# A cross-attention and LoRA mixture layer on eight cores: row sums from accumulator outputs, squares on ScalarE, four raw pieces of W in the context, loads of W ahead of stores

## The chip, the cores and the metric

The kernel runs on all 8 cores of one Trainium2 chip. The same program runs on each core, each on its own 256 of the 2048 tokens; there is no exchange between cores. The time is that of the slowest core, in microseconds of device time. A core has a TensorE (matmuls into PSUM), a VectorE, a ScalarE, a GpSimd and a sync engine (SP), each with its own queue of instructions in program order; they wait for each other by semaphores. In this kernel all transfers between memory and chip are issued by SP.

## The reference, cut to what matters

```
def fake_quant(x, scale, zp):
    q = clip(round(x / scale + zp), 0.0, 255.0)
    return (q - zp) * scale

x1 = x + tanh(g_xattn) * (fake_quant(layernorm(x)) @ fake_quant(ctx))          # per batch: 1024x2048 @ 2048x2048

y = layernorm(x1)
base = y @ base_W.T                                                            # 2048x2048
probs = softmax(y @ router_W.T)                                                # 8 experts
w = the two largest of probs, scaled to sum 1, zero for the others
inc = einsum('bser,erd->bsd', (y @ lora_A) * w, lora_B)                        # rank 16 for each expert
out = x1 + tanh(g_ffn) * (base + 2.0 * inc)
```

`layernorm` takes away the row's mean and divides by the root of the row's variance plus 1e-5. x, ctx and W are fp32.

## The kernel before

A core has 256 rows of x, in two halves m = 0, 1 of 128. The 2048 columns are worked on in NB = 4 blocks of 512.

**The context stage.** ctx comes in 16 pieces of 1 MB (index q; four for each column block), into five staging buffers. ScalarE turns a piece into unsigned integers (`ctx_to_u16`, L403), VectorE clips it and takes it to bf16 (`ctx_widen`, L533), TensorE multiplies it for both halves (`unit_piece`, L814). VectorE also sums the quantized pieces, and TensorE makes column sums of them (`col_sums`, `col_sums_end`), which correct for the zero point. When the four pieces of a block are through, VectorE adds the column term and the product to x (`x1_block`, L553 and L557; for the last block `x1_last`, L565 and L571). The result is x1, which stays in `x_rows`. Before the change a `bn_stats` of VectorE follows for every block and half (`x1_stats`, L577), and `x1_mean` joins them to mean and variance.

**W in pieces.** W comes in NP = 32 pieces of 0.5 MB (index i, list `PIECES`): pieces 0 to 9 and 10 to 15 belong to output blocks 0 and 1, 16 to 23 to block 2, 24 to 31 to block 3. Since fp32 products are made of three matmuls of split operands, every piece is split: ScalarE writes the high part (`w_hi`, L411), VectorE subtracts it from the piece (`w_lo`, L623). There are HL = 6 buffers for the two parts, so both are at most six pieces ahead of TensorE. Pieces 0 to 5 have buffers of their own (`w_raw`), all later ones go through a ring of six (`w_ring`), where load i waits until `w_lo` of piece i - 6 is done.

**Raw pieces.** Pieces 0 to 5 are multiplied by x1 itself, before its mean is known (`raw_piece`); the term of the mean is put right later, with the sum of the six raw pieces (`raw_sum`, `mean_term`). The last column block of x1 is centred first (`centre`) and transposed on TensorE (`transpose_centred`, L861) after raw piece TURN_PE = 4; the other three blocks are transposed uncentred (`transpose_x1`) and shifted by the mean later (`shift`, `shift_hi`, `shift_lo`). From piece 6 on TensorE uses the centred x1.

**What sets the order.** The order of every engine is written out by tables at the top of the program. W_AFTER says behind which context piece SP issues which piece of W; CONVERT_AT says where in the context ScalarE and VectorE split a raw piece, RAW_AT where TensorE multiplies it, TRANSPOSE_AT, SPLIT_AT and STATS_AT where the blocks of x1 are transposed, split and measured. The tables from ROUTER_PE on say behind which piece i of W each engine does its other steps: AR_AT splits the LoRA and router matrix, NORM_AT makes the root and its reciprocal, ROUTER_AT, EXP_AT and WEIGHTS_AT are the router, MEAN_ROWS_AT and SPLIT_SUM_AT make the mean's term, ADD_ROW_AT adds a row term to x1, LB_AT splits the second LoRA matrix, MID_AT splits the scaled LoRA rows, OUT_AT is the first output add. The router products of TensorE stand behind piece ROUTER_PE.

**The end.** Behind piece 23 (LORA_PE) TensorE ends blocks 0, 1 and 2 with the LoRA products, and VectorE adds them to x1 (`add_out`, L690). SP stores each block in two halves (`store`, L335). Before the change SP issues the stores of blocks 0 and 1 behind load 26 and then the loads of pieces 27 to 31.

Of the kernel before, what the change touches and what calls it, by code (L numbers as in the profile page):

```python
# [14 lines left out]
P = 128  # L15
# [39 lines left out]
W_AFTER = {6: (0,), 11: (1,), 12: (2,), 15: (3, 4, 5)}  # L55

CONVERT_AT = {7: 0, 11: 1, 12: 2}

RAW_AT = {7: 0, 11: 1, 12: 2}


TRANSPOSE_AT = {4: 0, 8: 1, 12: 2}
SPLIT_AT = {6: 0, 10: 1, 13: 2}

STATS_AT = {8: 0, 11: 1, 14: 2}
# [9 lines left out]
ROUTER_PE, MEAN_ROWS_PE, MID_PE, TERM_PE, LORA_PE = 14, 6, 20, 21, 23  # L75
AR_AT, NORM_AT, ROUTER_AT, MEAN_ROWS_AT, EXP_AT, WEIGHTS_AT, LB_AT, MID_AT = 14, 17, 18, 16, 20, 20, 23, 24
RAW_SUM_AT, SPLIT_SUM_AT, ADD_ROW_AT, OUT_AT = {15: 1, 16: 2, 17: 3, 18: 4, 19: 5}, 21, {19: 0, 22: 1}, 26

SHIFT_AT, SHIFT_HI_AT, SHIFT_LO_AT = {9: 0, 11: 1, 13: 2}, {10: 0, 13: 1, 15: 2}, {11: 0, 13: 1, 14: 2}
# [16 lines left out]
def build(nc, x, ctx, wt, ar, lb, scal, out):  # L96
    es = ExitStack()
    with es:
# [37 lines left out]
        arr = at("ar_stage", CST + 32 * KIB, [P, K, AR], F32)  # L136
        rh = at("x1T_hi", HR, [P, KR, TOK], F32R)
# [29 lines left out]
        st2 = keep("bn_chunks_x1", [P, M, NB * 6], F32, 4 * M * NB * 6)  # L167
        mv = keep("x1_mean_var", [P, M, 2], F32, 8 * M)
# [70 lines left out]
        rl_ready = sem("rl_ready")  # L239
        negm_ready = sem("negm_ready")  # L240
# [52 lines left out]
        def x1_at(c, m):  # L293

            return c + 1 + (m if c == NB - 1 else 0)
# [15 lines left out]
        def _(sp):  # L311
# [36 lines left out]
            for i in range(NRAW + 1, NP):  # L348
                load_w(i)
                if i == NRAW + RING - 1:  # L350
                    sp.wait_ge(tc_ready, M)
                    sp.dma_start(lbr[:, :], lb).then_inc(lb_in, 16)
                if i == NP - 6:
                    store(0)
                    store(1)
            store(NB - 2)
# [19 lines left out]
        def _(act):  # L376
# [75 lines left out]
            act.wait_ge(var2_ready, 1)  # L452
            act.activation(sd[:, :], ve[:, :], ACT.Sqrt).then_inc(std2_ready, 1)
            for i in range(NRAW + 1, NP):
                w_hi(i)
                if i in SHIFT_HI_AT:
                    shift_hi(SHIFT_HI_AT[i])
                if i == MEAN_ROWS_AT:
                    act.wait_ge(meanp_ready, 1)
                    act.wait_ge(shifted, 2 * RB - 1)  # L460
                    act.activation(mbh[:, :], meanp, ACT.Copy).then_inc(mbh_ready, 1)
                if i in ADD_ROW_AT:
                    m = ADD_ROW_AT[i]
# [24 lines left out]
        def _(dve):  # L488
# [60 lines left out]
            def x1_block(c):  # L549

                dve.wait_ge(col_done, c + 1)
                blk = xg[:, :, cols(c)]
                dve.scalar_tensor_tensor(out=blk, in0=colp[c % 2][:, :].unsqueeze(1).to_broadcast([P, M, NW]),  # L553
                                         scalar=cd1, in1=blk, op0=ALU.mult, op1=ALU.add).then_inc(col_added, 1)
                dve.wait_ge(pe_unit, M * (CP * c + CP))
                dve.wait_ge(col_added, c + 1)
                dve.scalar_tensor_tensor(out=blk, in0=acc[c % 2][:, :, :], scalar=cg, in1=blk, op0=ALU.mult,  # L557
                                         op1=ALU.add).then_inc(x1_ready, 1)

            def x1_last():  # L560
# [6 lines left out]
                for m in range(M):  # L567
                    dve.wait_ge(pe_unit, M * (NC - 1) + m + 1)
                    dve.wait_ge(col_added, c + m + 1)
                    blk = xg[:, m, cols(c)]  # L570
                    dve.scalar_tensor_tensor(out=blk, in0=acc[c % 2][:, m, :], scalar=cg, in1=blk, op0=ALU.mult,  # L571
                                             op1=ALU.add).then_inc(x1_ready, 1)
                    x1_stats(c, m)

            def x1_stats(c, m):
                dve.wait_ge(x1_ready, x1_at(c, m))
                link(dve.bn_stats(st2[:, m, 6 * c:6 * c + 6], xg[:, m, cols(c)]), wait=False)  # L577
# [145 lines left out]
            for q in range(NC):  # L723
# [26 lines left out]
            for i in range(NRAW + 1, NP):  # L750
# [42 lines left out]
        def _(pe):  # L793
# [214 lines left out]
```

## Time and profile before

| | |
|---|---|
| three runs | 185.68, 188.3, 193.24 us, median 188.3 |
| the profiled execution | 183.78 us |
| its span on the slowest core (core 0) | 182.1 us |
| the spans of the other cores | 172.5 to 181.0 us |
| TensorE busy | 149.4 us (82%) |
| VectorE busy | 130.7 us (72%) |
| ScalarE busy | 90.0 us (49%) |
| transferred | 40.04 MB, 220 GB/s over the span |

The span is the time from a core's first instruction to its last. A row of a timeline gives start and length; a time in brackets behind it is how long the engine stood idle before it, and what released it. In the chain of waits every step is followed back to what released it. The granted clock (PEclk) is TensorE's, as a share of 2.4 GHz. A matmul's length in a timeline is longer than the step to the next one, since matmuls are pipelined; the text therefore works with starts.

### The profile page before, as it was taken

Reading aid. Unit: us, or ns where it says so; the run is one execution under the profiler, and the core shown is the slowest. Engines: PE = TensorE matmul, PEld = TensorE weight load, DVE = VectorE, ACT = ScalarE, POOL = GpSimd, SP = SyncE. Lnnn points to the kernel's source line nnn. Section 1 sums busy time; section 2 is a strip of 40 time slices with the busy share of each in tenths; the row PEclk is TensorE's granted clock in tenths of the full one; section 3 lists DMA queues with packets and bytes.
Section 4 is the critical chain, followed back from the end, with each engine's and each line's share of the span. In section 5 each row is a group of like instructions: output and inputs, shape, how many; then the busy total and the mean of one; then the engine's idle time right before and its main releaser. Section 6 shows DMA issues by size and latency. Waiting matters only on the chain.

```text
span 182.1 us, 1961 instructions; the slowest of 8 cores (172.5 to 182.1 us)
## 1 busy us (share of the span) xinstructions
PE 149.4 (82%) x728; PEld 109.4 (60%) x728; DVE 130.7 (72%) x188; ACT 90.0 (49%) x79; POOL 1.7 (1%) x13
## 2 busy tenths in 40 slices
PE   0004698854998999999999999999999999279992
PEld 0003453411653674678888889988888888067880
DVE  2288986866699998999979999989992320095011
ACT  6037684659575796637467796024960000262000
POOL 3000000000000000000000000000000000000000
PEclk9999999997899999999999999999999999957999
DMA  4999999999999999989999536633300099963003
GB/s 118 216 288 340 320 342 326 298 341 344 315 333 302 337 331 306 311 286 319 325 348 276 219 116 161 188 117 115 115 4 0 0 138 107 334 228 115 4 0 115
DMA packets 9081, 40.04 MB, mean 220 GB/s; under 512 B 1136, under 2 KB 1136, under 8 KB 6768
## 3 DMA queue, kind: packets, MB, share of 16 engines
q1 hardware_dynamic: 9072, 39.92, 72.9%
q8 instruction: 6, 0.10, 0.2%
q14 instruction: 3, 0.02, 0.1%
HBM read 37.82 MB, written 2.10 MB: 219 GB/s over the span
## 4 chain that ended last, share of the span: by engine, by line
PE 61%; DMA 24%; DVE 6%; ACT 3%; SPq 2%; issue 1%; DVEq 0%
DMA ctx_stage<-in_ctx 18%; PE acc L844 8%; PE acc L846 7%; PE acc L845 7%; PE acc L814 7%; DMA w_ring<-in_wt 6%; PE aT_psum L844 4%; PE aT_psum L845 4%; PE aT_psum L846 4%; PE sums_psum L846 4%; PE sums_psum L844 4%; PE sums_psum L845 4%; PE acc L921 3%; ACT ctx_u L403 2%; PE sums_psum L831 1%; DVE ctx_quant L533 1%
## 5 line engine op out<-in xcount | busy, mean ns | idle before, releaser
L623 DVE TENSOR_TENSOR w_lo<-w_ring,w_hi 128x1024 fp32r<-128x1024 f32 x26 | 31.3, 1220 | 13.3 <-ACT w_hi L411 13.1
L403 ACT ACTIVATE ctx_u<-ctx_stage,scalars,constants 128x2048 uint16<-128x2048 f32 x16 | 33.4, 2093 | 14.4 <-DMA ctx_stage<-in_ctx 14.4
L411 ACT ACTIVATE w_hi<-w_ring 128x1024 fp32r<-128x1024 f32 x26 | 27.1, 1053 | 27.1 <-DMA w_ring<-in_wt 27.0
L814 PE MATMUL acc<-ctx_quant,aT 128*128 128x512 bf16 x128 | 32.1, 401 | 5.8 <-DVE ctx_quant L533 5.8
L844 PE MATMUL acc<-w_hi,x1cT_hi 128*128 128x512 f32 x64 | 26.4, 412 | 4.7 <-DVE w_lo L623 4.7
L845 PE MATMUL acc<-w_lo,x1cT_hi 128*128 128x512 f32 x64 | 26.0, 406 | 0.0
L846 PE MATMUL acc<-w_hi,x1cT_lo 128*128 128x512 f32 x64 | 25.9, 404 | 0.0
L814 PEld LDWEIGHTS acc<-ctx_quant,aT 128*128 128x128 bf16 x128 | 12.2, 102 | 22.2 <-DVE ctx_quant L533 7.7
L802 PE MATMUL aT_psum<-identity_bf,a_rows 128*128 128x128 bf16 x32 | 3.9, 309 | 17.9 <-DVE a_rows L521 17.7
L844 PEld LDWEIGHTS acc<-w_hi,x1cT_hi 128*128 128x128 f32 x64 | 12.7, 198 | 7.8 <-DVE w_lo L623 5.1
L533 DVE TENSOR_SCALAR ctx_quant<-ctx_u 128x2048 bf16<-128x2048 uint16 x16 | 11.0, 690 | 5.6 <-ACT ctx_u L403 5.5
L846 PEld LDWEIGHTS acc<-w_hi,x1cT_lo 128*128 128x128 f32 x64 | 12.7, 198 | 2.8
L845 PEld LDWEIGHTS acc<-w_lo,x1cT_hi 128*128 128x128 f32 x64 | 12.7, 199 | 2.7
L802 PEld LDWEIGHTS aT_psum<-identity_bf,a_rows 128*128 128x128 bf16 x32 | 3.1, 139 | 18.5 <-issue 13.8
L844 PE MATMUL sums_psum<-w_hi,x1cT_hi 128*128 128x512 f32 x32 | 12.6, 392 | 0.0
L846 PE MATMUL sums_psum<-w_hi,x1cT_lo 128*128 128x512 f32 x32 | 12.5, 390 | 0.0
L845 PE MATMUL sums_psum<-w_lo,x1cT_hi 128*128 128x512 f32 x32 | 12.5, 389 | 0.0
L690 DVE SCALAR_TENSOR_TENSOR x_rows<-acc,gate_rstd,x_rows 128x512 f32<-128x512 f32 x4 | 3.0, 751 | 11.3 <-PE acc L846 11.3
L844 PE MATMUL aT_psum<-w_hi,x1T_hi 128*128 128x512 f32 x24 | 10.2, 425 | 0.0
L845 PE MATMUL aT_psum<-w_lo,x1T_hi 128*128 128x512 f32 x24 | 9.4, 391 | 0.0
L846 PE MATMUL aT_psum<-w_hi,x1T_lo 128*128 128x512 f32 x24 | 9.4, 390 | 0.0
L547 DVE TENSOR_TENSOR ctx_sums<-ctx_sums,ctx_quant 128x2048 f16<-128x2048 f16 x7 | 8.6, 1226 | 0.2
(156 smaller groups left out, 226.2 us busy)
## 6 DMA issues: line engine op xcount, KB each, us to landing
ctx_stage<-in_ctx SPq DMA_DIRECT2D x16, 1024.0 KB, 15.9
w_ring<-in_wt SPq DMA_DIRECT2D x26, 512.0 KB, 9.8
w_raw<-in_wt SPq DMA_DIRECT2D x6, 512.0 KB, 17.6
x_rows<-in_x SPq DMA_DIRECT2D x4, 512.0 KB, 7.6
out<-x_rows SPq DMA_DIRECT2D x8, 256.0 KB, 3.4
ar_stage<-in_ar SPq DMA_DIRECT2D x1, 1088.0 KB, 8.4
lb_stage<-in_lb SPq DMA_DIRECT2D x1, 1024.0 KB, 10.6
scalars<-in_scal SPq DMA_DIRECT2D x1, 3.0 KB, 1.6
```

Of the source, the lines that this page charges most:

```text
L403: act.activation(ctxu[:, q % QS, :, :], cst[q % CS][:, :, :], ACT.Identity, scale=inv2, bias=z2).then_inc(cu_ready, 1)
L411: act.activation(wh[i % HL][:, :], src[:, :], ACT.Copy).then_inc(wh_ready, 1)
L533: dve.tensor_scalar(ctxq[:, q % QS, :, :], ctxu[:, q % QS, :, :], TOP, -MID, ALU.min, ALU.add)\
L547: dve.tensor_tensor(to, to, ctxq[:, q % QS, :, :], ALU.add).then_inc(csum_ready, 1)
L623: dve.tensor_tensor(wl[i % HL][:, :], src[:, :], wh[i % HL][:, :].bitcast(F32), ALU.subtract).then_inc(wl_ready, 1)
L690: dve.scalar_tensor_tensor(out=blk, in0=bank(n, m), scalar=gr[:, m:m + 1], in1=blk, op0=ALU.mult, op1=ALU.add).then_inc(c_added, 1)
L802: ins = pe.transpose(tpa[:, k, :], anat[m][:, k * P:(k + 1) * P], idb[:, :])
L814: ins = pe.matmul(acc[c % 2][:, m, :], aT[:, k, tok(m)], ctxq[:, q % QS, kk, :], start=(k == 0), stop=(k == K - 1))
L844: pe.matmul(out_, lh_, rh_, start=first, stop=False)
L845: pe.matmul(out_, lh_, rl_, start=False, stop=False)
L846: return pe.matmul(out_, ll_, rh_, start=False, stop=final)
L921: pe.matmul(arp[m][:, 0:2 * AR], ch[:, k, tok(m)], arv[:, k, :, :].rearrange("p s n -> p (s n)"), start=(k == 0), stop=False, skip_group_c ...
```

## The change

- VectorE's last add of every block (`x1_products`, new) is done for each half apart and gives the row sum of what it writes as a second output. The eight `bn_stats` and the two aggregates of x1 are gone. A reduce over the four sums of a row gives the mean.
- The variance comes from two passes of ScalarE (Square, with the negated mean as bias and its sum as second output) behind `w_hi` of pieces 15 and 17; the output goes to a buffer that lies over `ar_stage`, so the first waits until that matrix has been split (`arl_ready`). `x1_var` and the root move to pieces 17 and 18.
- Four raw pieces instead of three lie in the context: SP loads pieces 0 to 3 earlier, ScalarE, VectorE and TensorE work on piece 3 behind context piece 12 and on the others sooner.
- TensorE's transposes of a block wait for each half by itself.
- Steps behind pieces of W move by one or two pieces (router products behind piece 15 instead of 14, root, router, table load for Exp and others later).
- SP issues all loads of W ahead of all stores.

```diff
-W_AFTER = {6: (0,), 11: (1,), 12: (2,), 15: (3, 4, 5)}
-CONVERT_AT = {7: 0, 11: 1, 12: 2}
-RAW_AT = {7: 0, 11: 1, 12: 2}
-TRANSPOSE_AT = {4: 0, 8: 1, 12: 2}
+W_AFTER = {5: (0,), 9: (1,), 11: (2,), 12: (3,), 15: (4, 5)}
+CONVERT_AT = {5: 0, 9: 1, 11: 2, 12: 3}
+RAW_AT = {7: 0, 9: 1, 11: 2, 12: 3}
+TRANSPOSE_AT = {4: 0, 9: 1, 12: 2}
 SPLIT_AT = {6: 0, 10: 1, 13: 2}
-STATS_AT = {8: 0, 11: 1, 14: 2}
@@ the steps behind pieces of W
-ROUTER_PE, MEAN_ROWS_PE, MID_PE, TERM_PE, LORA_PE = 14, 6, 20, 21, 23
-AR_AT, NORM_AT, ROUTER_AT, MEAN_ROWS_AT, EXP_AT, WEIGHTS_AT, LB_AT, MID_AT = 14, 17, 18, 16, 20, 20, 23, 24
-RAW_SUM_AT, SPLIT_SUM_AT, ADD_ROW_AT, OUT_AT = {15: 1, 16: 2, 17: 3, 18: 4, 19: 5}, 21, {19: 0, 22: 1}, 26
-SHIFT_AT, SHIFT_HI_AT, SHIFT_LO_AT = {9: 0, 11: 1, 13: 2}, {10: 0, 13: 1, 15: 2}, {11: 0, 13: 1, 14: 2}
+ROUTER_PE, MEAN_ROWS_PE, MID_PE, TERM_PE, LORA_PE = 15, 6, 21, 20, 23
+AR_AT, NORM_AT, ROUTER_AT, MEAN_ROWS_AT, EXP_AT, WEIGHTS_AT, LB_AT, MID_AT = 14, 18, 19, 16, 21, 21, 22, 23
+RAW_SUM_AT, SPLIT_SUM_AT, ADD_ROW_AT, OUT_AT = {15: 1, 16: 2, 17: 3, 19: 4, 21: 5}, 21, {18: 0, 19: 1}, 26
+SHIFT_AT, SHIFT_HI_AT, SHIFT_LO_AT = {9: 0, 11: 1, 12: 2}, {11: 0, 12: 1, 14: 2}, {11: 0, 12: 1, 14: 2}
+SQUARES_AT = {15: 0, 17: 1}
@@ sync engine
-                if i == NP - 6:
-                    store(0)
-                    store(1)
-            store(NB - 2)
+            for n in range(NB - 1):
+                store(n)
             store(NB - 1)
@@ ScalarE, behind w_hi(i)
-            act.wait_ge(var2_ready, 1)
-            act.activation(sd[:, :], ve[:, :], ACT.Sqrt).then_inc(std2_ready, 1)
+                if i in SQUARES_AT:
+                    m = SQUARES_AT[i]
+                    act.wait_ge(arl_ready, 1)
+                    if m > 0:
+                        act.wait_ge(squares_ready, m)
+                    act.activation(squares[:, :], xg[:, m, :], ACT.Square, bias=negm[:, m:m + 1],
+                                   accum_out=sumsq[:, m:m + 1]).then_inc(squares_ready, 1)
+                if i == NORM_AT:
+                    act.wait_ge(var2_ready, 1)
+                    act.activation(sd[:, :], ve[:, :], ACT.Sqrt).then_inc(std2_ready, 1)
@@ VectorE, at the end of x1_block and of x1_last
-                dve.scalar_tensor_tensor(out=blk, in0=acc[c % 2][:, :, :], scalar=cg, in1=blk, op0=ALU.mult,
-                                         op1=ALU.add).then_inc(x1_ready, 1)
+                for m in range(M):
+                    x1_products(c, m)
+
+            def x1_products(c, m):
+                blk = xg[:, m, cols(c)]
+                dve.scalar_tensor_tensor(out=blk, in0=acc[c % 2][:, m, :], scalar=cg, in1=blk, op0=ALU.mult,
+                                         op1=ALU.add, accum_out=part1[:, m, c:c + 1]).then_inc(x1_ready, 1)
@@ VectorE
             def x1_mean():
-                dve.wait_ge(s_chain, link.n)
-                for m in range(M):
-                    link(dve.bn_aggr(mv[:, m, :], st2[:, m, :]), wait=m == M - 1)
-                dve.tensor_scalar(negm[:, :], mv[:, :, 0], -1.0, None, ALU.mult).then_inc(negm_ready, 1)
-                dve.tensor_scalar(ve[:, :], mv[:, :, 1], EPS, None, ALU.add).then_inc(var2_ready, 1)
+                dve.wait_ge(x1_ready, x1_at(NB - 1, M - 1))
+                dve.tensor_reduce(sum1[:, :], part1[:, :, :], AX.X, ALU.add).then_inc(sums_ready, 1)
+                dve.wait_ge(sums_ready, 1)
+                dve.tensor_scalar(negm[:, :], sum1[:, :], -1.0 / D, None, ALU.mult).then_inc(negm_ready, 1)
+
+            def x1_var():
+                dve.wait_ge(squares_ready, M)
+                dve.tensor_scalar(ve[:, :], sumsq[:, :], 1.0 / D, EPS, ALU.mult, ALU.add).then_inc(var2_ready, 1)
```

In three places the order of the instructions matters for what follows. The first is the end of the sync engine's queue. `w_ring4`, `w_ring5` and `w_ring0` at the top are pieces 24, 25 and 26, `w_ring1` to `w_ring5` under them pieces 27 to 31. Before:

```order
L330 DMA w_ring4_66<-in_wt 128x1024
L330 DMA w_ring5_67<-in_wt 128x1024
L330 DMA w_ring0_62<-in_wt 128x1024
L335 DMA out_0<-x_rows_49 128x512 x4
L330 DMA w_ring1_63<-in_wt 128x1024
L330 DMA w_ring2_64<-in_wt 128x1024
L330 DMA w_ring3_65<-in_wt 128x1024
L330 DMA w_ring4_66<-in_wt 128x1024
L330 DMA w_ring5_67<-in_wt 128x1024
L335 DMA out_0<-x_rows_49 128x512 x4
```

Now:

```order
L334 DMA w_ring4_66<-in_wt 128x1024
L334 DMA w_ring5_67<-in_wt 128x1024
L334 DMA w_ring0_62<-in_wt 128x1024
L334 DMA w_ring1_63<-in_wt 128x1024
L334 DMA w_ring2_64<-in_wt 128x1024
L334 DMA w_ring3_65<-in_wt 128x1024
L334 DMA w_ring4_66<-in_wt 128x1024
L334 DMA w_ring5_67<-in_wt 128x1024
L339 DMA out_0<-x_rows_49 128x512 x8
```

The five loads stand ahead of all eight stores. The second place is the sync engine's queue around context pieces 11 to 15 (`ctx_stage1` is piece 11 in its first row here, `ctx_stage0` piece 15 in its last). Before:

```order
L315 DMA ctx_stage1_69<-in_ctx 128x2048
L330 DMA w_raw1_85<-in_wt 128x1024
L315 DMA ctx_stage2_70<-in_ctx 128x2048
L330 DMA w_raw2_86<-in_wt 128x1024
L315 DMA ctx_stage3_71<-in_ctx 128x2048
L315 DMA ctx_stage4_72<-in_ctx 128x2048
L315 DMA ctx_stage0_68<-in_ctx 128x2048
L330 DMA w_raw3_87<-in_wt 128x1024
L330 DMA w_raw4_88<-in_wt 128x1024
L330 DMA w_raw5_89<-in_wt 128x1024
L330 DMA w_ring4_66<-in_wt 128x1024
```

Now:

```order
L334 DMA w_raw1_86<-in_wt 128x1024
L319 DMA ctx_stage0_68<-in_ctx 128x2048
L319 DMA ctx_stage1_69<-in_ctx 128x2048
L334 DMA w_raw2_87<-in_wt 128x1024
L319 DMA ctx_stage2_70<-in_ctx 128x2048
L334 DMA w_raw3_88<-in_wt 128x1024
L319 DMA ctx_stage3_71<-in_ctx 128x2048
L319 DMA ctx_stage4_72<-in_ctx 128x2048
L319 DMA ctx_stage0_68<-in_ctx 128x2048
L334 DMA w_raw4_89<-in_wt 128x1024
L334 DMA w_raw5_90<-in_wt 128x1024
L334 DMA w_ring4_66<-in_wt 128x1024
```

Four loads of raw pieces of W, 0 to 3, now stand ahead of context pieces 13, 14 and 15 (`ctx_stage3`, `ctx_stage4`, `ctx_stage0`), and two (4, 5) behind; it was three and three. The third place is VectorE's queue from context piece 15 to the centring of the last block. Before:

```order
L533 TENSOR_SCALAR ctx_quant_61<-ctx_u16_60 128x2048
L623 TENSOR_TENSOR w_lo3_99<-w_raw3_87,w_hi3_93 128x1024
L623 TENSOR_TENSOR w_lo4_100<-w_raw4_88,w_hi4_94 128x1024
L565 SCALAR_TENSOR_TENSOR x_rows_49<-sums_psum1,constants_113,x_rows_49 128x512 x2
L571 SCALAR_TENSOR_TENSOR x_rows_49<-acc1,constants_113,x_rows_49 128x512
L577 BN_STATS bn_chunks_x1_115<-x_rows_49 128x6
L571 SCALAR_TENSOR_TENSOR x_rows_49<-acc1,constants_113,x_rows_49 128x512
L577 BN_STATS bn_chunks_x1_115<-x_rows_49 128x6
L582 BN_AGGR x1_mean_var_116<-bn_chunks_x1_115 128x2 x2
L583 TENSOR_SCALAR x1_mean_negated_121<-x1_mean_var_116 128x2
L584 TENSOR_SCALAR x1_var_eps_117<-x1_mean_var_116 128x2
L588 TENSOR_SCALAR x_rows_centred_51<-x_rows_49,x1_mean_negated_121 128x512
```

Now:

```order
L558 TENSOR_TENSOR ctx_sums1_56<-ctx_sums1_56,ctx_quant_61 128x2048
L544 TENSOR_SCALAR ctx_quant_61<-ctx_u16_60 128x2048
L635 TENSOR_TENSOR w_lo4_101<-w_raw4_89,w_hi4_95 128x1024
L581 SCALAR_TENSOR_TENSOR x_rows_49<-sums_psum1,constants_114,x_rows_49 128x512 x2
L573 SCALAR_TENSOR_TENSOR x_rows_49,x1_block_sums_116<-acc1,constants_114,x_rows_49 128x512 x2
L590 TENSOR_REDUCE x1_row_sums_117<-x1_block_sums_116 128x2
L592 TENSOR_SCALAR x1_mean_negated_123<-x1_row_sums_117 128x2
L600 TENSOR_SCALAR x_rows_centred_51<-x_rows_49,x1_mean_negated_123 128x512
L635 TENSOR_TENSOR w_lo5_102<-w_raw5_90,w_hi5_96 128x1024
```

One subtraction of a raw piece has moved up into the context, and behind the last adds stand a reduce and a negation where four statistics instructions, a negation and the variance were.

## Rows read from the trace of the kernel before

**Rows 1.** The cores: span and mean granted clock of each.

```profile
core 0: 182.1 us, clock 0.972
...
core 5: 180.8 us, clock 0.990
```

**Rows 2.** Chain of waits of core 0, from 140 us: start, length, what.

```profile
147.29 10.68 DMA w_ring<-in_wt
...
159.08 1.24 DVE w_lo L623
```

**Rows 3.** Issues of the sync engine, core 0, from 120 us: start, length, what.

```profile
144.82 2.43 SPq L335 DMA_DIRECT2D out<-x_rows  x4
...
147.29 2.38 SPq L330 DMA_DIRECT2D w_ring<-in_wt  x5
```

**Rows 4.** Timeline of VectorE, core 0: subtractions of pieces 25 and 26.

```profile
135.49 2.35 DVE L623 TENSOR_TENSOR w_lo<-w_ring,w_hi 128x1024 fp32r<-128x1024 f32 x2
```

**Rows 5.** Timeline of TensorE, core 0: first of piece 27, and the last.

```profile
160.36 0.79 PE L844 MATMUL acc<-w_hi,x1cT_hi 128*128 128x512 f32 x1 [4.70 <-DVE w_lo L623]
...
178.06 0.39 PE L846 MATMUL acc<-w_hi,x1cT_lo 128*128 128x512 f32 x1
```

**Rows 6.** Timeline of TensorE, core 7: first of piece 27, and the last.

```profile
153.70 0.50 PE L844 MATMUL acc<-w_hi,x1cT_hi 128*128 128x512 f32 x1 [0.27 <-DVE w_lo L623]
...
168.65 0.39 PE L846 MATMUL acc<-w_hi,x1cT_lo 128*128 128x512 f32 x1
```

**Rows 7.** Busy time of each engine by stretch, granted clock, DMA share, GB/s.

```profile
64.00:68.00 4.00, 4.00 (x23) 3.19 (x21) 3.97 (x6) 3.79 (x4) 0.00 (x0) 1.00 1.00 333
...
85.00:155.00 70.00, 70.00 (x343) 59.13 (x342) 53.69 (x72) 31.01 (x30) 0.00 (x0) 1.00 0.58 153
...
160.00:165.00 5.00, 4.64 (x11) 3.67 (x12) 4.93 (x6) 3.46 (x4) 0.00 (x0) 0.50 0.62 209
```

**Rows 8.** Timeline of TensorE, core 5: first of piece 27, and the last.

```profile
160.27 0.80 PE L844 MATMUL acc<-w_hi,x1cT_hi 128*128 128x512 f32 x1 [4.25 <-DVE w_lo L623]
...
176.72 0.39 PE L846 MATMUL acc<-w_hi,x1cT_lo 128*128 128x512 f32 x1
```

**Rows 9.** Timeline of ScalarE, core 0: context pieces 12 and 15.

```profile
58.64 2.10 ACT L403 ACTIVATE ctx_u<-ctx_stage,scalars,constants 128x2048 uint16<-128x2048 f32 x1 [1.83 <-DMA ctx_stage<-in_ctx]
...
69.52 2.09 ACT L403 ACTIVATE ctx_u<-ctx_stage,scalars,constants 128x2048 uint16<-128x2048 f32 x1 [1.39 <-DMA ctx_stage<-in_ctx]
```

**Rows 10.** Chain of waits of core 0, TensorE at the context's end.

```profile
73.44 1.73 PE acc L814 x8
...
80.63 0.87 PE acc L861 x8
```

**Rows 11.** Timeline of VectorE, core 0: column terms, aggregates, centred rows.

```profile
75.04 1.40 DVE L565 SCALAR_TENSOR_TENSOR x_rows<-sums_psum,constants,x_rows 128x512 f32<-128x512 f32 x2
...
79.24 0.39 DVE L582 BATCH_NORM_AGGREGATE x_mean_var<-bn_chunks_x 128x2 f32<-128x24 f32 x2
...
79.86 0.49 DVE L588 TENSOR_SCALAR x_rows_centred<-x_rows,x_mean_negated 128x512 f32<-128x512 f32 x1
```

**Rows 12.** Groups by line and shape: count, busy us and mean ns of one.

```profile
L557 DVE SCALAR_TENSOR_TENSOR x_rows<-acc,constants,x_rows 128x1024 f32<-128x1024 f32 x3 | 3.9, 1284 | 0.3
...
L571 DVE SCALAR_TENSOR_TENSOR x_rows<-acc,constants,x_rows 128x512 f32<-128x512 f32 x2 | 1.5, 738 | 0.0
...
L577 DVE BATCH_NORM_STATS2 bn_chunks_x<-x_rows 128x6 f32<-128x512 f32 x8 | 5.2, 685 | 0.1
...
L466 ACT ACTIVATE x_rows<-x_rows,row_terms 128x2048 f32<-128x2048 f32 x2 | 4.0, 1996 | 0.0
```

**Rows 13.** Timelines of VectorE (piece 15) and TensorE (router products), core 0.

```profile
107.52 1.22 DVE L623 TENSOR_TENSOR w_lo<-w_ring,w_hi 128x1024 fp32r<-128x1024 f32 x1
...
109.38 0.28 PE L921 MATMUL acc<-ar_hi_lo,x1cT_hi 128*128 128x272 f32 x1
```

**Rows 14.** Waits by engine and line: us in total, times, longest.

```profile
ACT exp_logits L482 <- DVE logits_minus_max L661: 8.1, 1, 8.1
```

More of the change, by code:

```diff
@@ L136, in build @@
         arr = at("ar_stage", CST + 32 * KIB, [P, K, AR], F32)
+        squares = at("squares", CST + 32 * KIB, [P, D], BF16)
         rh = at("x1T_hi", HR, [P, KR, TOK], F32R)
@@ L166, in build @@
         st = keep("bn_chunks_x", [P, M, NB * 6], F32, 4 * M * NB * 6)
-        st2 = keep("bn_chunks_x1", [P, M, NB * 6], F32, 4 * M * NB * 6)
-        mv = keep("x1_mean_var", [P, M, 2], F32, 8 * M)
+        part1 = keep("x1_block_sums", [P, M, NB], F32, 4 * M * NB)
+        sum1 = keep("x1_row_sums", [P, M], F32, 4 * M)
+        sumsq = keep("x1_square_sums", [P, M], F32, 4 * M)
         ve = keep("x1_var_eps", [P, M], F32, 4 * M)
@@ L239, in build @@
         rl_ready = sem("rl_ready")
+        sums_ready = sem("sums_ready")
+        squares_ready = sem("squares_ready")
         negm_ready = sem("negm_ready")
@@ L293, in x1_at @@
         def x1_at(c, m):
-            return c + 1 + (m if c == NB - 1 else 0)
+            return M * c + m + 1
         def split(c, m):
@@ L465, in _ @@
                     act.wait_ge(centred0, 1)
+                    act.wait_ge(squares_ready, m + 1)
                     act.activation(xg[:, m, :], xg[:, m, :], ACT.Identity, bias=crow[:, m:m + 1])\
@@ L569, in x1_last @@
                     dve.wait_ge(col_added, c + m + 1)
[L570 to L577, printed above, removed]
-            def x1_mean():
-                dve.wait_ge(s_chain, link.n)
-                for m in range(M):
-                    link(dve.bn_aggr(mv[:, m, :], st2[:, m, :]), wait=m == M - 1)
-                dve.tensor_scalar(negm[:, :], mv[:, :, 0], -1.0, None, ALU.mult).then_inc(negm_ready, 1)
-                dve.tensor_scalar(ve[:, :], mv[:, :, 1], EPS, None, ALU.add).then_inc(var2_ready, 1)
+                    x1_products(c, m)
+            def x1_mean():
+                dve.wait_ge(x1_ready, x1_at(NB - 1, M - 1))
[5 more added lines that the diff above has]
+                dve.tensor_scalar(ve[:, :], sumsq[:, :], 1.0 / D, EPS, ALU.mult, ALU.add).then_inc(var2_ready, 1)
             def centre():
@@ L736, in _ @@
                     w_lo(CONVERT_AT[q])
-                if q in STATS_AT:
-                    for m in range(M):
-                        x1_stats(STATS_AT[q], m)
             for i in range(len(CONVERT_AT), LATE):
@@ L772, in _ @@
                         .then_inc(lbl_ready, 1)
+                if i == NORM_AT - 1:
+                    x1_var()
                 if i == NORM_AT:
@@ L848, in transpose_x1 @@
             def transpose_x1(c):
-                pe.wait_ge(x1_ready, c + 1)
                 for m in range(M):
+                    pe.wait_ge(x1_ready, x1_at(c, m))
                     for kk in range(PK):
```

## The prediction

> **What bounds the kernel now.** I read the cores first: core 0 sets the span with 182.1 us, core 5, which loses less in the tail (below), ends at 180.8 [rows 1], and the profiled execution took 183.78 us, so 1.68 us lie around the span. Then the chain of waits of core 0, from its end backwards. At 160.36 us it leaves TensorE for the only time in the second half: VectorE's `w_lo`, ScalarE's `w_hi`, a load of W of 10.68 us that was issued at 147.29 [rows 2]. So the next question was why a load of W goes out that late, and the sync engine's own issues answer it [rows 3]. Five loads, pieces 27 to 31, stand behind the four stores of column blocks 0 and 1, and a store waits in the queue until VectorE has added its block, at 144.82. What the loads themselves wait for was there long before: load 31, the last, needs `wl_ready` 26, that is `w_lo` of piece 25, and the two subtractions that end with piece 26 ran from 135.49 to 137.84 [rows 4].
>
> TensorE pays twice. On core 0 it stands for 4.70 us before piece 27, and then it runs slowly: from 160.36 to the last matmul's start at 178.06 are 17.70 us [rows 5], where core 7, which waited only 0.27 us, needs 168.65 - 153.70 = 14.95 for the same work [rows 6]. The granted clock in 160 to 165 us is 0.50, that is 1.2 instead of 2.4 GHz [rows 7]; TensorE had been idle just before. The tail therefore costs core 0 4.70 + 2.75 = 7.45 us. Core 5: 4.25 us of standing and 176.72 - 160.27 - 14.95 = 1.50 of slow running [rows 8], 5.75 together.
>
> The other place is the end of the context. The 16 context pieces come as fast as the queue delivers: ScalarE waits for piece 12 until 58.64 and for piece 15 until 69.52 [rows 9], at a DMA share of 1.00 and 333 GB/s [rows 7]. Behind piece 15 TensorE runs without a gap: its products end at 73.44 + 1.73 = 75.17, then raw pieces 3 and 4 until 80.63, where the centred block is transposed [rows 10]. VectorE's mean ends just in time, the centred rows at 79.86 + 0.49 = 80.35 [rows 11].
>
> **Part 1, loads ahead of the stores.** Loads 27 to 31 now wait for `w_lo` of pieces 21 to 25 alone. If VectorE keeps its pace they are all issued before about 140. One of them is 0.52 MB, 1.6 us at 333 GB/s, and TensorE comes to piece 27 only at about 160.36 - 4.70 - 1 = 154.7 (the 1 is the gain of part 2), so more than 10 us are to spare. The wait goes and so does the half clock: 7.45 us on core 0, 5.75 on core 5. Core 0 would end at 182.1 - 7.45 = 174.65, core 5 at 180.8 - 5.75 = 175.05. Core 5 now sets the span, so the whole is worth 182.1 - 175.05 = 7.05 us. The stores of blocks 0 and 1 still leave when their add is done, while TensorE works on pieces 24 to 30; block 2's likewise; the last two stores end the kernel as before. Nothing is late in their stead, as long as the subtractions of pieces 21 to 25 keep their pace.
>
> **Part 2, four raw pieces in the context.** One more load of 0.52 MB (W3) stands ahead of context pieces 13 to 15. At 333 GB/s that is 1.6 us, so piece 15's products end at 75.17 + 1.6 = 76.8. One raw piece is left instead of two; two took 80.63 - 75.17 = 5.46 us, so one takes 2.73, and the transposes start at 79.5 instead of 80.63: gain 1.1 us. From both sides: if the queue hides the extra load the gain is 2.7; if raw piece 3 finds no room in the context the loss is 1.6. I take 1.1, since the DMA share is 1.00. What can spoil it is the place at piece 12: raw piece 3 needs `w_lo` 3, which stands on VectorE behind the column block's add, and by the durations here it comes with no slack.
>
> **Part 3, sums as accumulator outputs.** It takes away eight statistics of 685 ns [rows 12] and two aggregates of together 0.39 us [rows 11]. It splits three adds of 1284 ns in two of 738 [rows 12], 0.19 us more each, and adds a reduce over four numbers, which I put at one aggregate, 0.2 us. Only the end of the context is on the path. There the new order after piece 15 is: column terms (1.40 us, from 1.73 us before the products' end, so done 0.33 before it), two adds to +1.15, reduce and negation to +1.5, centred rows to +2.0 us. Raw piece 4 runs until +2.73, so the mean is hidden, with 0.7 us to spare. What the accumulator output costs on VectorE no row shows. Its bounds are nothing over 738 ns, and the 1284 ns of the next longer form. I take nothing, as the same form has a row at 738 and the accumulator writes only one number in a row.
>
> "Vector Engine (DVE) Microarchitecture Reference" of the Trainium skill, section "Points that are easy to get wrong", speaks against that: it says that a scalar-tensor-tensor whose two sources are both non-bf16 and in SBUF runs at half rate, because no read port is left for the accumulator. Here one of the two sources is in PSUM, and no row shows the pair with an accumulator. By the rule, if it holds for this pair too, the sum would be that of the second rival.
>
> **Part 4, squares on ScalarE.** Two passes over 128x2048. The nearest row is the row-term add, 1996 ns [rows 12]; above it I allow 0.3 us for the accumulator. They go behind `w_hi` of pieces 15 and 17, and the first also waits for `arl_ready`, which VectorE sets. Queued behind them are all later `w_hi`. ScalarE is busy for only 31.0 of the 70 us from 85 to 155 [rows 7], so some 4.5 us fit; without that cover each pass would cost its 2 us. The tightest place I find is piece 15 itself. It now runs before the router products, which start at 109.38 in the kernel before; with 1.1 us gained TensorE wants it at 108.3. VectorE began its subtraction at 107.52 and ended it at 108.74 [rows 13], and should be up to 1 us earlier as its mean is shorter. Cost 0 to 0.4; I take 0.2.
>
> **Sum.** 7.05 + 1.1 - 0.2 = 7.95 us off 183.78: 175.8 us for an execution like the profiled one. The three runs have a median of 188.3 us (185.68 to 193.24), 4.5 more than that execution. If this surplus stays whole the time is 180.3; if it is more of the same tail, which differed from core to core by 7 us here, it goes too. I can't tell and take the middle: 178.0 us.
>
> **Rivals.**
> 1. *The tail goes, but TensorE waits anew at a handover* (raw piece 3, or a piece between 15 and 24 whose `w_hi` stands behind a square, the table load or the router). For: no slack at two places by my own sums. Against: in the kernel before, TensorE is busy without a break from 85 to 155 us [rows 7], so the handovers had slack. Price: the 0.9 us of parts 2 to 4 and up to 2 more, about 3 us: 178.0 + 3 = 181.
> 2. *The accumulating add takes 1284 ns.* The add of block 2 then takes 1.1 us longer right in front of `w_lo` 3, and the mean ends at +3.1 instead of +2.0, 0.4 behind raw piece 4. That is 1.5 us: 179.5. For it speaks that the bound is open; against it, that the same form with the same sources takes 738 ns and the accumulator adds nothing to read.
> 3. *The loads stay late.* Their release is `w_lo`, so a VectorE that lags by over 10 us at pieces 21 to 25 moves the stall instead of removing it. Then 187. Against it: `w_lo` 26 was done 17 us before TensorE ended piece 26.
> 4. *Slower.* ScalarE holds at the first square (waiting for `arl_ready`) so long that TensorE uses up its six buffers of W; from there each piece would run at ScalarE's pace and at half the clock, 5.1 us instead of 2.73. Six pieces of 2.73 us are 16 us of cover. For the kernel to be slower by over 2%, TensorE would have to stand for some 12 us beyond it (the 8 gained and 2% of 188.3): over 192. The longest wait of ScalarE in that part of the trace is 8.1 us [rows 14], and it hid.
>
> **How the numbers follow.** Forecast 0.62 (178.0, own range 175.5 to 180.5), rival 1 0.20 (181), rival 2 0.07 (179.5), rival 3 0.07 (187), rival 4 0.04 (over 192). The range reaches from 174 (the surplus gone, the context's gain 2.7) to 184 (rival 1 with the surplus whole); outside lie rivals 3 and 4 and a little at the lower end. Over 2% faster means below 184.5; about 2% is what a measurement of this kernel can tell from no change. The forecast, rival 2 and nearly all of rival 1 lie below: 0.87. Within 2%: rival 3 and the rest, 0.09. Slower: 0.04.
>
> **What would show it.** In the changed profile: loads 27 to 31 issued before the first store; no wait of TensorE before piece 27 and a granted clock of 1.00 from there to the end; the transposes of the centred block at 79 to 80 us; ScalarE's context piece 15 at about 71 instead of 69.5; the accumulating add at 738 ns. A new idle time of TensorE between piece 3 and piece 24 is rival 1, an add near 1.3 us rival 2. The prediction fails if TensorE still stands before piece 27, or if the cores' ends still differ by several us after the tail is gone.

## The result, and the profile after

| | median of 6 runs | lowest to highest | profiled execution | its span |
|---|---|---|---|---|
| before | 187.57 us | 184.63 to 193.24 | 183.78 us | 182.1 us (core 0) |
| after | 179.67 us | 179.14 to 180.10 | 179.14 us | 177.4 us (core 2) |

The changed kernel takes 0.9703 of the time (95% interval 0.9656 to 0.9751). The ratio leaves out executions over 1.5% above the fastest of their kernel, and the kernel before varies by more than that through its own tail, so medians stand beside ratios below.

The cores first, as in [rows 1]: span and mean granted clock of TensorE.

```profile
core 0: 176.9 us, clock 0.936
...
core 2: 177.4 us, clock 0.950
core 3: 175.4 us, clock 0.949
...
core 5: 175.3 us, clock 0.956
```

The ends lie 2.1 us apart, where they lay 9.6 us apart. But the clock fell on every core. Stretches of core 2 tell where (busy time of each engine with its instructions, then the granted clock, the DMA share and GB/s), the answer to [rows 7]:

```profile
75.00:80.00 5.00, 5.00 (x28) 4.21 (x27) 4.89 (x12) 1.97 (x4) 0.00 (x0) 1.00 0.99 299
80.00:85.00 5.00, 5.00 (x24) 4.22 (x23) 3.20 (x5) 3.02 (x3) 0.00 (x0) 0.91 1.01 318
90.00:95.00 5.00, 5.00 (x21) 4.16 (x20) 4.97 (x5) 1.67 (x2) 0.00 (x0) 0.81 0.99 333
110.00:115.00 5.00, 5.00 (x29) 4.51 (x28) 4.85 (x11) 4.04 (x5) 0.00 (x0) 0.82 0.70 213
115.00:120.00 5.00, 5.00 (x45) 5.00 (x44) 3.33 (x6) 4.87 (x5) 0.00 (x0) 1.00 0.64 209
140.00:145.00 5.00, 5.00 (x20) 4.16 (x20) 3.92 (x4) 4.99 (x6) 0.00 (x0) 0.81 0.20 56
155.00:160.00 5.00, 5.00 (x24) 4.14 (x23) 2.01 (x2) 1.06 (x1) 0.00 (x0) 1.00 0.26 95
```

TensorE is busy without a break, yet 90 to 95 us holds 21 products where 155 to 160 holds 24. The clock is 0.81 there, neither of the two levels (1.00 is 2.4 GHz, 0.50 is 1.2); core 0 of the kernel before had 1.00 in all of 85 to 155 us [rows 7].

The loads of W and the stores on the sync engine's queue (start, length, operation, count), the answer to [rows 3], and then all that TensorE waited for on core 2 (us in total, times, longest):

```profile
79.52 64.58 SPq L334 DMA_DIRECT2D w_ring<-in_wt  x20
147.85 27.07 SPq L339 DMA_DIRECT2D out<-x_rows  x8
```

```profile
PE aT_psum L813 <- DVE a_rows L532: 18.1, 3, 14.0
PE acc L825 <- DVE ctx_quant L544: 3.9, 3, 1.9
PE acc L864 <- DVE x_rows L573: 0.4, 1, 0.4
```

All loads are out at 79.52 + 64.58 = 144.1 us, ahead of the first store, and no wait for a piece of W is left. The end of the context on VectorE of core 2, and the last product of raw piece 4 with the transposes behind it:

```profile
74.48 0.74 DVE L573 SCALAR_TENSOR_TENSOR x_rows<-acc,constants,x_rows 128x512 f32<-128x512 f32 x1
75.15 0.09 DVE L573 DVE_READ_ACCUMULATOR x_rows<-acc,constants,x_rows 128x1 f32 x1
75.15 0.75 DVE L573 SCALAR_TENSOR_TENSOR x_rows<-acc,constants,x_rows 128x512 f32<-128x512 f32 x1
...
75.94 0.16 DVE L590 TENSOR_REDUCE x_row_sums<-x_block_sums 128x2 f32<-128x8 f32 x1
76.14 0.17 DVE L592 TENSOR_SCALAR x_mean_negated<-x_row_sums 128x2 f32<-128x2 f32 x1
76.34 0.49 DVE L600 TENSOR_SCALAR x_rows_centred<-x_rows,x_mean_negated 128x512 f32<-128x512 f32 x1
```

```profile
77.20 0.39 PE L857 MATMUL aT_psum<-w_hi,x1T_lo 128*128 128x512 f32 x1
77.43 1.03 PE L872 MATMUL acc<-identity_f,x_rows_centred 128*128 128x128 f32 x8
```

The transposes start without a wait, at 77.43 us (on core 0 at 76.62, where its timeline had 80.47 before). The groups of the adds and of the squares (busy us, mean ns of one | idle before):

```profile
L573 DVE SCALAR_TENSOR_TENSOR x_rows<-acc,constants,x_rows 128x512 f32<-128x512 f32 x8 | 5.7, 748 | 0.3
L463 ACT ACTIVATE squares<-x_rows,x_mean_negated 128x2048 bf16<-128x2048 f32 x2 | 4.0, 1996 | 1.8 <-DVE ar_hi_lo L776 1.8
L463 ACT ACTIVATION_READ_ACCUMULATOR squares<-x_rows,x_mean_negated 128x1 f32 x2 | 0.4, 186 | 0.0
```

### The profile page after: what moved, and what is told of

Its sections match the earlier page's. It is cut to its first block, busy times and chain, and to the rows that moved or that the text cites. A ratio compares the mean times of both kernels' runs of the same rounds, so it can differ in the third digit from the quotient of the medians.

```text
span 177.4 us, 1963 instructions; the slowest of 8 cores (175.3 to 177.4 us)
## 1 busy us (share of the span) xinstructions
PE 151.1 (85%) x723; PEld 112.7 (64%) x728; DVE 126.8 (71%) x190; ACT 93.7 (53%) x83; POOL 1.7 (1%) x13
## 4 chain that ended last, share of the span: by engine, by line
PE 59%; DMA 30%; ACT 4%; SPq 3%; DVE 2%; issue 0%
DMA ctx_stage<-in_ctx 30%; PE acc L855 9%; PE acc L856 9%; PE acc L857 9%; PE sums_psum L857 5%; PE sums_psum L855 5%; PE sums_psum L856 5%; ACT ctx_u L405 4%; PE acc L932 3%; PE aT_psum L855 3%; PE aT_psum L856 3%; PE aT_psum L857 3%; PE acc L825 2%; SPq L319 2%; PE acc L934 1%; SPq L344 1%
## 5 line engine op out<-in xcount | busy, mean ns | idle before, releaser
L825 PE MATMUL acc<-ctx_quant,aT 128*128 128x512 bf16 x123 | 30.1, 388 | 4.2 <-DVE ctx_quant L544 3.9
L855 PE MATMUL sums_psum<-w_hi,x1cT_hi 128*128 128x512 f32 x32 | 13.3, 416 | 0.0
L857 PE MATMUL sums_psum<-w_hi,x1cT_lo 128*128 128x512 f32 x32 | 13.2, 413 | 0.0
L856 PE MATMUL sums_psum<-w_lo,x1cT_hi 128*128 128x512 f32 x32 | 13.2, 412 | 0.0
```

Source lines behind the costliest of these rows:

```text
L825: ins = pe.matmul(acc[c % 2][:, m, :], aT[:, k, tok(m)], ctxq[:, q % QS, kk, :], start=(k == 0), stop=(k == K - 1))
L855: pe.matmul(out_, lh_, rh_, start=first, stop=False)
L856: pe.matmul(out_, lh_, rl_, start=False, stop=False)
L857: return pe.matmul(out_, ll_, rh_, start=False, stop=final)
```

## The experiments

Three questions: is the slow clock the change's doing; what is each of the three parts worth; and what does the mean cost if it is not hidden. For each run the profile gives, as a mean over the eight cores, the start of ScalarE's context piece 15, the start of the transposes, and the time from there to the start of the last product ("W stretch"). The runs were made in four blocks, each beside executions of the kernel before: e1 to e4, e5 to e8, e9 to e11, and e12. The kernel before had medians of 180.52, 179.93, 179.86 and 180.91 us in them, and the ratios are to it.

| run | median us (runs) | ratio, interval | piece 15 | transposes | W stretch (lowest to highest) | stand before piece 27 |
|---|---|---|---|---|---|---|
| first profile of before | | | 68.73 | 79.86 | 94.15 (90.03 to 97.59) | 0.27 to 5.54 |
| first profile of after | | | 68.33 | 76.81 | 95.82 (95.06 to 96.22) | none |
| e1 before | 181.22 (10) | 0.9987, 0.9859 to 1.0114 | 67.11 | 78.55 | 91.18 (89.49 to 94.83) | 0 to 1.80 |
| e2 tail alone | 175.17 (4) | 0.9769, 0.9672 to 0.9866 | 66.70 | 78.11 | 89.52 (89.46 to 89.72) | none |
| e3 old tail | 176.71 (4) | 0.9819, 0.9684 to 0.9955 | 68.08 | 76.77 | 90.70 (89.55 to 91.67) | 0 to 1.67 |
| e4 three pieces | 174.62 (4) | 0.9732, 0.9634 to 0.9830 | 66.89 | 78.12 | 89.55 (89.54 to 89.55) | none |
| e5 after | 173.45 (4) | 0.9812, 0.9773 to 0.9851 | 68.31 | 76.92 | 89.68 (89.54 to 90.49) | none |
| e6 without sums | 187.79 (6) | none | 68.77 | 78.63 | 93.10 (89.84 to 102.81) | none |
| e7 sums alone | 180.46 (4) | 1.0178, 1.0045 to 1.0310 | 66.67 | 77.96 | 92.27 (89.55 to 96.50) | 0 to 4.68 |
| e8 tail alone | 175.14 (7) | 0.9885, 0.9842 to 0.9928 | 67.13 | 78.56 | 89.54 (89.47 to 89.76) | none |
| e9 without sums | 187.60 (5) | none | 67.90 | 77.92 | 89.86 (89.83 to 89.94) | none |
| e10 split end | 174.05 (6) | 0.9804, 0.9736 to 0.9872 | 68.22 | 76.94 | 89.90 (89.55 to 90.97) | none |
| e11 after | 173.70 (6) | 0.9786, 0.9702 to 0.9869 | 68.74 | 77.31 | 90.06 (89.55 to 90.88) | none |
| e12 late mean | 174.95 (6) | 0.9845, 0.9754 to 0.9937 | 68.27 | 77.63 | 89.94 (89.92 to 89.97) | none |

**Both kernels once more (e1, e5, e11).** No edit.

> The kernel before, unchanged, for a second profile of it. In the profile of the changed kernel the granted clock of all eight cores is 0.81 from about 85 to 115 us and again near 135 us, and twelve products take 24/21 of their time there; in the first profile of the kernel before it is 1.00 throughout that stretch. Theory 'the change brings the slow clock': this second profile shows 1.00 again from 85 to 150 us, a mean clock of 0.97 to 1.00 on every core, and about 184 us. Rival 'the slow clock comes with most executions of either kernel': 0.81 in part of 85 to 150 us on every core, a mean clock near 0.94, and 186 to 188 us. Ratio to the kernel before: 1.00 by either.

> The changed kernel, unchanged, for a second profile beside the others. In its first profile the granted clock was 0.81 in two stretches on all cores, and from the transposes of the centred block to the last product's start it needed 95 to 96 us; the four kernels run so far need 89.5 to 89.8 for the same products wherever TensorE doesn't stand, at a clock near 1.00. Theory 'the slow clock came with the execution, not with the change': clock 0.98 to 1.00 here, the transposes at 76.8 us, the last product's start at 166.4, 172.8 us in all, about 1.5 to 2 us below the kernel with three pieces (174.6). Rival 'the change brings it, and both undone parts took it away' (the old tail and the three pieces each ran at 1.00): 0.81 again on all cores, 178 to 180 us.

> The changed kernel once more, beside the one with the split end and the one without accumulator outputs. Theory 'the slow clock came with the execution': 173.0 to 173.9 us at 1.00, as in e5. Rival 'chips differ and this one may be as the first': 0.81 in two stretches on all cores, 179 to 180 us, and then the kernel before stands at 184 to 188 us.

The changed kernel ran on two chips, ten times, at 173.09 to 174.68 us, with a mean clock of 0.980 to 1.000 on every core. Its medians are 0.964 and 0.966 of those of the kernel before. Core 0 of e5 and then core 0 of the first profile of after, in stretches (columns as above):

```profile
85.00:115.00 30.00, 30.00 (x160) 25.91 (x159) 28.67 (x31) 20.69 (x21) 0.00 (x0) 1.00 0.73 248
```

```profile
85.00:115.00 30.00, 30.00 (x127) 25.40 (x126) 28.03 (x31) 20.96 (x21) 0.00 (x0) 0.81 0.72 229
```

So the edits alone don't bring the slow clock. All six executions of the first measurement had it (mean clocks of 0.936 to 0.956), none of the ten later ones; what brought it isn't shown. It costs the first profile 95.82 - 89.55 = 6.3 us of W stretch, and 179.67 - 6.3 = 173.4 is close to what e5 measures. Where the kernel before is concerned, 46 executions beside these runs and e1's ten showed no core's mean clock under 0.969. Whether its first six runs, 7 us above these, had the slow clock in part is open: the one execution of that time that was profiled had 1.00 in the stretch from 85 to 155 us.

At full clock the changed kernel waits in two places where the first profile did not. On core 3 of e11, the slowest of that profile, TensorE first waits for VectorE at the start of piece 10:

```profile
92.68 0.39 PE L857 MATMUL acc<-w_hi,x1cT_lo 128*128 128x512 f32 x1
93.72 0.47 PE L855 MATMUL acc<-w_hi,x1cT_hi 128*128 128x512 f32 x1 [0.65 <-DVE x1cT_lo L614]
```

Then the first product of piece 15 starts only when VectorE's subtraction of that piece has ended, at 106.36 + 1.22 = 107.58 us:

```profile
106.36 1.22 DVE L635 TENSOR_TENSOR w_lo<-w_ring,w_hi 128x1024 fp32r<-128x1024 f32 x1
...
107.24 0.39 PE L857 MATMUL acc<-w_hi,x1cT_lo 128*128 128x512 f32 x1
107.64 0.50 PE L855 MATMUL acc<-w_hi,x1cT_hi 128*128 128x512 f32 x1
```

The steps to these products are 1.04 and 0.40 us where 0.23 is usual. This core's W stretch is 90.88 us, core 1's 89.55. Five of the 24 cores of e5, e10 and e11 stand at piece 10 for 0.2 to 0.8 us, all with context piece 15 at 69.1 us or later; no core of e4 or e12, where the transposes come later, does.

**The tail (e2, e8 and e3).** The kernel before with the loads of W first, and the changed kernel with the old order:

```diff
-                if i == NP - 6:
-                    store(0)
-                    store(1)
-            store(NB - 2)
+            for n in range(NB - 1):
+                store(n)
```

> The kernel before with one edit, all loads of W ahead of all stores. Theory of the prediction: it carries nearly all of the gain, TensorE doesn't stand before piece 27, the transposes of the centred block stay at 79 to 81 us; 187.6 - 7 = 180.6 us, 1 us above the changed kernel. Rival 'the context gave more than 1.1 us' (the changed kernel's transposes came at 77.6 instead of 80.6): 3 us above the changed kernel, 182.7. If the tail cost less in the usual execution than in the profiled one: over 184.

> The kernel before with the loads ahead of the stores alone, once more, to stand beside the changed kernel in the same hours. Both theories: 175 us where the clock is 1.00. If all kernels of this call show 0.81, it is the chip or its hour: then this one shows it too, and the kernel before as well.

> The changed kernel with the stores of blocks 0 and 1 back between the loads, as in the kernel before. Theory of the prediction: the wait before piece 27 is back (2 to 5 us on each core, then half clock on some), 179.7 + 6 = 185 to 187 us. Rival 'the tail only looked long because the cores were apart': 181 to 183 us. If the slow clock needs an unbroken TensorE, it stays as in the changed kernel, since the stretch ahead of piece 27 is the same.

By medians it is worth 180.52 - 175.17 = 5.4 and 179.93 - 175.14 = 4.8 us alone; by the ratios of the table it is 2.3 and 1.2%. The transposes don't move (78.1 and 78.6 against 78.55). Taken back from the changed kernel it costs about 176.71 - 173.45 = 3.3 us (e3 and e5 stand in different blocks), less than I expected for it, and TensorE stands again on core 0 of e3:

```profile
154.20 0.50 PE L857 MATMUL acc<-w_hi,x1cT_hi 128*128 128x512 f32 x1 [1.67 <-DVE w_lo L637]
```

The stand is no fixed sum: 0.3 to 5.5 us over the cores of one profile, 0 to 1.8 and 0 to 4.7 in others (core 1 of e1 stands another 2.09 before piece 28). With it the kernel before varies from 176 to 184 us in the four blocks. Without it the W stretch is 89.5 to 89.8 us on 40 of the 48 cores of e2, e4, e5, e8, e10 and e11, on three chips, and the longest is 90.97.

**The fourth raw piece (e4).** The changed kernel with the four tables of the context put back:

```diff
-W_AFTER = {5: (0,), 9: (1,), 11: (2,), 12: (3,), 15: (4, 5)}
+W_AFTER = {6: (0,), 11: (1,), 12: (2,), 15: (3, 4, 5)}
-CONVERT_AT = {5: 0, 9: 1, 11: 2, 12: 3}
+CONVERT_AT = {7: 0, 11: 1, 12: 2}
...
```

> The changed kernel with three raw pieces in the context, at the places of the kernel before (the tables of the loads, the subtractions, the products and the transposes of blocks 0 to 2 put back). Theory of the prediction: the transposes of the centred block come 1.1 us later, 180.8 us. Rival 'the fourth load of W costs the context nothing': they come 2.7 us later, 182.4 us. If the fourth piece only moved work that was hidden: 179.7 us.

It is 1.2 and 0.9 us slower than e5 and e11. Over the runs with three pieces (e1, e2, e4, e7, e8) piece 15 comes at 66.90 and the transposes at 78.26; over those with four and the new sums (e3, e5, e10, e11) at 68.34 and 76.99. So the extra load costs the context 1.4 us and the transposes still come 1.27 us earlier. The means of single runs differ by up to 0.7 us within either set, so the tenths are not certain; the two sets do not overlap.

**The sums (e7, e6, e9, e12).** e7 has them alone, with three pieces and the old tail (and the moved steps behind pieces of W). e6 and e9 are the kernel before with the new tail (diff above) and the four tables of the changed kernel, but with the old statistics. e12 is the changed kernel with two statistics put in front of the mean:

```diff
+                for m in range(M):
+                    link(dve.bn_stats(st[:, m, 0:6], xg[:, m, cols(NB - 1)]), wait=False)
+                dve.wait_ge(s_chain, link.n)
                 dve.tensor_reduce(sum1[:, :], part1[:, :, :], AX.X, ALU.add)
```

> The changed kernel with three pieces in the context and the old order of stores: of the change only the accumulator outputs and the squares are left. Theory of the prediction: they gain nothing by themselves, as the mean was hidden behind two raw pieces; the same time as the kernel before, 179.5 to 181.5 us, with TensorE standing before piece 27. Rival 'they pay by themselves' (the kernel with three pieces and the new tail was 0.5 us below the one with the tail alone): 178 us or less.

> The kernel before with the loads ahead of the stores and with four raw pieces in the context, but with the row statistics as they were. Theory of the prediction: the mean no longer hides behind the one raw piece that is left: after the products of context piece 15 it took 80.35 - 75.17 = 5.2 us in the kernel before, the raw piece covers 2.7, so TensorE stands 2.4 us before the transposes; they come 1 us later than with three pieces, and the time is 175.2 to 176.5 us (the stand may cost some half clock as well). Rival 'the accumulator outputs aren't needed for the fourth piece': no stand, 173 us.

> The loads ahead of the stores and four raw pieces, without the accumulator outputs, once more. In e6 cores 2 and 3 ran at a granted clock of 0.81 from the transposes to the end (185 us) in every execution, the other six at 1.00 (171.5 to 174.2 us), while the kernels between them on that chip ran at 1.00. Theory 'the slow clock goes with a loaded program on a chip, not with this kernel's edits': 1.00 on all cores here, 174 to 176 us, with TensorE standing about 1 us before the transposes and the transposes at 78.5, 1.6 us behind the changed kernel's. Rival 'the kernel with a stand before the transposes brings it': 0.81 again on some pair of cores, 187 us.

> The changed kernel with two row statistics of 685 ns added on VectorE between the last add of context piece 15 and the sum of the four block sums (their result isn't used), so that only the mean comes later, by about 1.4 us. In the profiles of the changed kernel the centred rows end within some 0.3 us of raw piece 4's end, so TensorE should stand 1.1 to 1.4 us before the transposes of the centred block, as it does (0.95) without the accumulator outputs. Theory 'the stand itself brings the slow clock': in most executions some pair of cores runs at a mean clock near 0.90 and the time is 185 to 188 us. Rival 'it is something else in the kernel without accumulator outputs': clock 0.98 to 1.00 on all cores and only the stand is paid, 174.8 to 175.2 us.

Alone the sums bring nothing: 180.46 against 179.93. Without them the fourth piece brings nothing either. TensorE stands before the transposes, as on core 2 of e6, and they come at 78.28 (mean of e6 and e9), where three pieces give 78.26:

```profile
78.30 1.09 PE L859 MATMUL acc<-identity_f,x_rows_centred 128*128 128x128 f32 x8 [0.95 <-DVE x_rows_centred L586]
```

The stand is 0.95 us, not 2.4. In the kernel before, two subtractions of W stood ahead of the column terms and the first add began 1.2 us behind the products (76.36 against 75.17 on core 0); with the four-piece table one of them has been done by then, and core 0 of e6 adds at 75.18, as the products end. From there the old chain takes 78.69 + 0.48 - 75.18 = 4.0 us. It ends at 79.17, and raw piece 4 ends 0.9 us before that. With the new sums and four pieces together the gain is there: in the block of e5 to e8 every execution of the changed kernel (173.09 to 173.88 us) lies below every one of the tail alone (174.57 to 175.87).

The execution of e9 without a slow core takes 174.97 us, 1.3 above e11. But that is not the median. In ten of the eleven executions of e6 and e9 one or two neighbouring pairs of cores, not always the same, ran at a mean clock of 0.89 to 0.90 and took 184 to 187 us. The cores of the profiled execution of e6:

```profile
core 1: 171.6 us, clock 0.997
core 2: 185.1 us, clock 0.897
core 3: 185.2 us, clock 0.898
core 4: 172.5 us, clock 0.999
```

Stretches of core 2, and of core 4 at the same place:

```profile
80.00:85.00 5.00, 5.00 (x23) 4.15 (x22) 4.76 (x6) 3.24 (x5) 0.00 (x0) 0.96 1.03 332
85.00:120.00 35.00, 35.00 (x168) 30.70 (x167) 30.80 (x35) 19.64 (x18) 0.00 (x0) 0.81 0.68 221
```

```profile
85.00:120.00 35.00, 35.00 (x189) 30.32 (x188) 33.18 (x46) 19.30 (x19) 0.00 (x0) 1.00 0.66 212
```

e12 was to tell whether the stand goes with it. It stands 0.62 to 0.89 us; core 0:

```profile
77.34 1.09 PE L875 MATMUL acc<-identity_f,x_rows_centred 128*128 128x128 f32 x8 [0.89 <-DVE x_rows_centred L603]
```

Four of its six executions took 174.12 to 175.15 us, 1 us over the changed kernel, and two took 186.74 and 187.46 with cores 0 and 1 at a mean clock of 0.90. My theory said most executions, the rival none; neither is right as written. Of the 95 other executions in the four blocks, none of whose profiles shows a stand at that place, not one has such a core. So the slow clock of a pair goes with the stand before the transposes, by count; why, and why pairs, isn't settled. The slow clock of the first profile of after is another case: it is on all eight cores, and no stand goes ahead of it.

**A shorter end (e10).** The last add in two halves of 256 columns, and its store likewise:

```diff
+            for h in range(2):
+                part = slice((NB - 1) * NW + h * NW // 2, (NB - 1) * NW + (h + 1) * NW // 2)
+                dve.scalar_tensor_tensor(out=xg[:, 1, part], in0=bank(NB - 1, 1)[:, h * NW // 2:(h + 1) * NW // 2],
...
```

> The changed kernel with the last add and its store in two halves of 256 columns each. From the last product the end is an add of 0.75 us and a store that lands 2.6 us after its issue. The first half's store leaves 0.35 us earlier and the last store carries half. If the store's time goes with its size: 0.35 + 1 us less, 172 us. If it is nearly all fixed: no gain, or 0.1 us loss from the second add's own start, 173.4 us.

No gain: 174.05 against 173.70 us. The rows of the last stores on core 0, first of e11 and then of e10 (KB each, median us to landing):

```profile
out<-x_rows SPq DMA_DIRECT2D x2, 256.0 KB, 2.3
```

```profile
out<-x_rows SPq DMA_DIRECT2D x2, 128.0 KB, 2.1
```

Half the bytes save 0.2 us. The changed kernel stays the fastest of all that ran.

## Why the prediction was right, and where it was not

The time lies in the range, but the sum was off in two places that nearly cancel. That 178.0 came so close to 179.67 is luck.

- **The tail** was read rightly: the loads go out first, TensorE doesn't stand, the ends draw together. Its size of 7.05 us is that of one execution; e2 and e8 give 5.4 and 4.8 by medians. The loads were out at 138.2 us on core 2 of e5 (expected: about 140), and at 144.1 where the slow clock stretched the stage.
- **The context** came out near its terms, as differences: 1.27 against 1.1 for the transposes, 1.4 against 1.6 for the extra load, and the centred rows at 76.34 + 0.49 - 74.85 = +1.98 against +2.0 behind the products of piece 15. The times that were to show it were missed: the transposes start at 75.67 to 78.00 us, not 79 to 80, and piece 15 at 68.27 on core 0, not 71. The first pair of profiles shows 3.05 between the transposes, because the context of the profiled execution before ran late: piece 15 at 68.73, against 67.11 in e1.
- **The accumulator outputs** cost nothing, as taken: 748 ns, with a read of 0.08 to 0.09 us that lies beside the next instruction. Rival 2 is out. "Vector Engine (DVE) Microarchitecture Reference" of the Trainium skill has the half rate for two sources in SBUF that are not bf16. These runs have no accumulating add of that pair; with one source in PSUM it takes 748 ns against 738 without the accumulator.
- **The squares** take 1996 + 186 = 2182 ns, within the 2.0 to 2.3 us allowed. The 0.2 us for the handover of piece 15 weren't paid in the first profile of after, where TensorE came there later under the slow clock. At full clock core 3 of e11 pays about that, and more at piece 10, which no term had. So rival 1 came true in small: this core loses 1.33 us of W stretch, where the rival's price was 3. Rivals 3 and 4 are out.
- **The step that failed** is one that the sum takes without a reason: that the clock stays at 1.00 from the transposes to piece 27, as in [rows 7]. It was 0.81 in part of that stretch on all eight cores, which cost 6.3 us. The sign that the prediction gave, "a granted clock of 1.00 from there to the end", is about the work from piece 27 on. It held on six cores; on cores 6 and 7 the clock was 0.81 once more, for 3.9 us from 157.7 and 157.5. No rival had a slow clock without a wait ahead of it.
- **The other step** is the surplus over the profiled execution, of which I took the middle without a row for it. At full clock the first profile of after would have ended at 177.4 - 6.4 = 171.0 (core 2: 95.96 - 89.55 = 6.4), where the sum put core 5 at 174.15. Of the 3.1 us between, 2.5 are the context's start (77.43 instead of 80.87 - 0.9) and 0.55 the W stretch (89.55, where core 5's rows gave 176.72 - 80.87 - 5.75 = 90.1). So no part of the surplus stayed, and 178.0 came close only since the clock took 6.3 us back.
- **The chance** of 0.87 for faster by over 2% came from the tail. By medians the tail alone does it (175.17 of 180.52 and 175.14 of 179.93); by the ratios of the table that isn't certain (0.9769 and 0.9885).

## What to carry to other kernels

A store that waits for a late result holds up every load behind it in its queue, so put loads whose condition is long met ahead of it. Two edits can be worth nothing apart and something together: the fourth piece takes away the work that hid the mean, and the sums shorten the mean until less work hides it. Before trusting a difference of two profiles, compare the same stretch (here from the transposes to the last product) over all cores and several executions; that split 3.05 us into 1.27 of the change and the rest of the execution.

## What the hardware showed that I had not expected

The granted clock has a level of 0.81 besides 1.00 and 0.50, with TensorE fully busy. It fell on all eight cores of the first profile of after at some 82 to 83 us, came back between 114.7 and 116.8, and was 0.81 again from about 131 to between 139 and 147; in e6 it fell on two cores only, at about 84 us, 5.6 behind the transposes at 78.30, and stayed to the end. "TensorE: Matmul & The Clock Gate" of the Trainium skill, section "Seeing it yourself", has such a third level, 13/16 of full speed, to which a peak-current limit takes a whole die once three of its cores run dense matmuls, and which holds while the load lasts. The level agrees (13/16 is 0.81). The rest agrees in part: in e6 only two cores of a die had it while the other two ran the same products at 1.00, and in the first profile it ended while TensorE was still busy. By that rule every kernel here would run nearly its whole W stretch at 0.81, which on core 2 of e6 costs 102.81 - 89.84 = 13 us; most executions on three chips don't.
